# Cross attention of a fused kernel: an f16 output projection, ACT-made queries and a new order of the finishing steps

## The chip, the cores and the metric

The kernel runs on one core of one Trainium2 chip. The metric is the device time of one execution in microseconds. TensorE is called PE here, VectorE DVE, ScalarE ACT, GpSimd POOL; SyncE starts the large transfers.

## The reference, cut to what matters

Four steps run one after the other on x (4 x 512 rows of 512 numbers). The change is in the third, a cross attention with 16 heads of 32 numbers; its keys and values are the same context tensor, in 4 groups.

```python
qh = q.reshape(b, s, 4, 4, 32).transpose(0, 2, 3, 1, 4)      # q = layernorm(x)
kh = k.reshape(b, s, 4, 32).transpose(0, 2, 1, 3)            # k = v = ctx_512
scores = jnp.einsum('bghsd,bgtd->bghst', qh, kh) * scale
probs = jax.nn.softmax(scores, axis=-1)
out = jnp.einsum('bghst,bgtd->bghsd', probs, vh)
out = out.transpose(0, 3, 1, 2, 4).reshape(b, s, 512)
x = x + tanh(g) * (out @ Wc.T + bc)
```

The fourth step is a mixture of experts; its last lines gather two expert rows for each row of x and add them with weights.

## The kernel before

The program is written out by hand for each engine; every engine runs its own list in order, and semaphores tie the lists together. The third step goes over the 2048 rows in 16 tiles i of 128 rows. A tile has 16 steps s, one for each head or each (group, block of keys). In each step PE does

- `scores_t(k)` (lines 1158 and 1159, two matmuls): the transposed scores, on which ACT takes the exponential (`exps`, line 1111). Two PSUM banks serve it in turn, so `scores_t(k)` waits for `exps(k - 2)`;
- `scores(n)` (line 1144, one matmul) with n = 16 i + s + 24: the plain scores of a head one and a half tiles ahead, of which DVE takes the row maximum (`peak`, line 1008). Three banks serve it, so `scores(n)` waits for `peak(n - 3)`;
- in odd steps `values` for two earlier steps (line 1169).

POOL adds the exponentials of the heads (lines 981 and 984). Bank 7 is shared by everything else, once or twice in a tile: the transposes of the queries (`queries`, line 1134) and their copies by ACT (`qcopy`, line 1104), the sums of the exponentials (`sums`, line 1177), the transpose of the maxima (`mturn`, line 1149), which DVE spreads with `spread_max` (line 1029), and the output projection (`project`, line 1183).

The finishing steps of a tile are done during the next one. DVE takes the reciprocal of the sums (line 1036), multiplies (line 1040, into `cot`), PE projects `cot` as f32 with the f32 weights WCT, and `residual` adds the bias and x (lines 1045, 1048) and takes the statistics (line 1051). The steps at which this stands in the lists:

```python
if s == 4 and i + 3 < NT: prep(i + 3)         # DVE
if s == 5 and i: normalise(i - 1)
if s == 7 and i + 1 < NT: split(i + 1)
if s == 8 and i + 3 < NT: low(i + 3)
if s == 9 and i: residual(i - 1)
if s == 12 and i + 1 < NT: spread_max(i + 1)
```

on DVE; on PE `sums(i - 1)` at s = 5, `project(i - 1)` at s = 8 and `mturn(i + 1)` at s = 11; on ACT `high(i + 3)` at s = 5. `prep` makes the normalised queries in f32, `high` their f16 head twice (ACT, line 1097), `low` the f16 rest twice (DVE, lines 1000 and 1002). `split` cuts the 16 maxima into three bf16 parts, four small instructions (lines 1016 to 1023).

Of the kernel before, what the change touches and what calls it, by code (L numbers as in the profile page):

```python
# [50 lines left out]
def bass_flamingo(nc, x, ctx_512, g_xattn, g_ffn, Wq, Wk, gamma_raw, w_gate, w_up, w_down,  # L51
                  Wc, bc, gate_kernel, w0, w1, wo, out):
    with ExitStack() as stack:
# [110 lines left out]
        WCT = R3[:, 0:2048]  # L164
# [14 lines left out]
        cu = R1[:, 14848:15360]  # L179
# [6 lines left out]
        vo_step = sem("vo_step"); mask_set = sem("mask_set")  # L186
# [6 lines left out]
        wc_ps = sem("wc_ps"); wc_used = sem("wc_used"); x3_done = sem("x3_done")  # L193
# [48 lines left out]
        gathered = [sem(f"gathered{t}") for t in range(NT)]  # L242
# [743 lines left out]

        def dve_c(v):
            dve_ln_scale(v, 2)
            nc.vector.tensor_reduce(mask, ident[:, :].rearrange("p (q j) -> p j q", j=4), AX, ALU.add).then_inc(mask_set, 1)
            v.wait_ge(ln_ready, 3)  # L990

            def prep(i):
                v.wait_ge(qhi, i * 2)
                v.wait_ge(qlo, i * 2)
                nc.vector.tensor_scalar(cz, X[:, i * D:(i + 1) * D], rstd[:, i:i + 1], nmr[:, i:i + 1],
                                        ALU.mult, ALU.add).then_inc(cz_ready, 1)

            def low(i):
                v.wait_ge(qhi, i * 2 + 2)
                nc.vector.tensor_tensor(parts(qs, 2), heads(cz), parts(qs, 0), ALU.subtract).then_inc(qlo, 1)  # L1000
                v.wait_ge(qlo, i * 2 + 1)
                nc.vector.tensor_copy(parts(qs, 3), parts(qs, 2)).then_inc(qlo, 1)
# [30 lines left out]
            def normalise(i):  # L1033
                v.wait_ge(sum_ps, i + 1)
                v.wait_ge(onorm, i)
                nc.vector.reciprocal(rcp, bank[7]).then_inc(rs_done, 1)  # L1036
                v.wait_ge(rs_done, i + 1)
                v.wait_ge(pv_ps, (i + 1) * NH)
                v.wait_ge(wc_ps, i)
                nc.vector.tensor_tensor(cot, bank[5 + i % 2], rcp, ALU.mult).then_inc(onorm, 1)  # L1040

            def residual(i):
                v.wait_ge(wc_ps, i + 1)
                v.wait_ge(x3_done, i)
                nc.vector.tensor_tensor(cu, bank[7], BC, ALU.add).then_inc(wc_used, 1)
                v.wait_ge(wc_used, i + 1)
                xt = X[:, i * D:(i + 1) * D]
                nc.vector.scalar_tensor_tensor(out=xt, in0=cu, scalar=tg[:, 1:2], in1=xt, op0=ALU.mult,
                                               op1=ALU.add).then_inc(x3_done, 1)
                v.wait_ge(x3_done, i + 1)  # L1050
                nc.vector.bn_stats(stats[:, i * 6:(i + 1) * 6], xt).then_inc(ln_stats, 1)
# [15 lines left out]
            prep(2)  # L1067
# [3 lines left out]
            for i in range(NT):  # L1071
                for s in range(NH):
                    n = i * NH + s + LEAD
                    if n < STEPS:
                        peak(n)
                    if s == 4 and i + 3 < NT:
                        prep(i + 3)
                    if s == 5 and i:
                        normalise(i - 1)
                    if s == 7 and i + 1 < NT:  # L1080
                        split(i + 1)
                    if s == 8 and i + 3 < NT:
                        low(i + 3)
                    if s == 9 and i:
                        residual(i - 1)
                    if s == 12 and i + 1 < NT:
                        spread_max(i + 1)
            dve_ln_var(v, 3, 0)
            normalise(NT - 1)
            residual(NT - 1)  # L1090

        def act_c(act):
            def high(i):
                act.wait_ge(cz_ready, i + 1)
# [24 lines left out]
            high(2)
            for i in range(NT):  # L1120
                for s in range(NH):
                    exps(i * NH + s)
                    if s == 0 and i + 2 < NT:
                        qcopy(i + 2, 0)
                    if s == 2 and i + 2 < NT:
                        qcopy(i + 2, 1)
                    if s == 5 and i + 3 < NT:
                        high(i + 3)

        def pe_c(pe):  # L1130
            def queries(i, half):
                pe.wait_ge(qlo, i * 2 + 2)
# [47 lines left out]
            def project(i):  # L1180
                pe.wait_ge(onorm, i + 1)
                for k in range(4):
                    mm = nc.tensor.matmul(bank[7], cot[:, k * P:(k + 1) * P], WCT[:, k * D:(k + 1) * D],  # L1183
                                          start=(k == 0), stop=(k == 3))
                mm.then_inc(wc_ps, 1)
# [16 lines left out]
            for i in range(NT):  # L1202
                for s in range(NH):
# [27 lines left out]
            sums(NT - 1)  # L1231
            project(NT - 1)
# [477 lines left out]
        def pool_gather(pool):  # L1710
            pool.wait_ge(y_out[0], (NSLOT + 1) // 2 * 16)
            pool.wait_ge(y_out[1], NSLOT // 2 * 16)
            for t in range(NT):
                for k in range(2):
# [3 lines left out]
                    ).then_inc(gathered[t], 16)  # L1718
# [97 lines left out]
```

## Time and profile before

| | |
|---|---|
| median of 3 runs | 2044.66 us (2041.67 to 2046.98) |
| profiled execution, its own time | 2041.38 us |
| its span | 2039.2 us |
| PE busy | 1646.3 us, 81% |
| DVE, ACT, POOL busy | 1468.3, 1052.2, 358.2 us |
| the 16 tiles of the cross attention | from about 754 to 1132 us of the span |

Busy time of an engine says how full it is, not what holds it up. For that the time between two like instructions of neighbouring tiles is read, and the idle time in front of an instruction with what ended it. A matmul's duration in a row is modelled and reaches over the start of the next; the distance between starts is what one costs.

### The profile page before, as it was taken

What the parts mean: (1) busy time and instruction counts of PE and PEld (TensorE: products, weight loads), DVE (VectorE), ACT (ScalarE), POOL (GpSimd) and SP (SyncE); (2) the same over time, 40 slices, a digit from 0 to 9 for tenths busy, and PEclk for the clock granted to TensorE, in tenths of its full rate; (3) what the DMA queues carried; (4) which work ended last, traced back from release to release, by engine and by line L of the source; (5) the groups of instructions that cost most, each with busy time, mean ns of one, the idle gap of its engine ahead of it and who ended that gap; (6) DMA issues with size and microseconds to landing.
All of it is one profiled execution on the core that took longest, in us unless ns stands there. A gap on an engine that the chain in (4) does not pass through costs nothing.

```text
span 2039.2 us, 34497 instructions
## 1 busy us (share of the span) xinstructions
PE 1646.3 (81%) x12582; PEld 1057.4 (52%) x12582; DVE 1468.3 (72%) x2223; ACT 1052.2 (52%) x1527; POOL 358.2 (18%) x313
## 2 busy tenths in 40 slices
PE   6666665777667769999998807999999999999980
PEld 3445544533333324444443705777777777777760
DVE  3999998888888868888885553656666666666634
ACT  5899999332232235555453323556555555555520
POOL 3000000300000016666667051000000000000006
PEclk9777778878898869999999557999999999999995
DMA  9311100000000000000000066766676676766707
GB/s 355 111 42 42 42 1 27 1 0 0 0 0 0 0 1 1 2 2 1 2 2 2 0 249 222 241 218 230 223 236 228 221 240 210 237 228 224 239 35 246
DMA packets 86619, 222.38 MB, mean 109 GB/s; under 512 B 7552, under 2 KB 7808, under 8 KB 86016
## 3 DMA queue, kind: packets, MB, share of 16 engines
q1 hardware_dynamic: 80880, 204.37, 29.6%
q0 software_dynamic: 5120, 16.78, 2.4%
q8 instruction: 58, 0.95, 0.2%
q14 instruction: 33, 0.27, 0.0%
q10 hardware_dynamic: 528, 0.02, 0.0%
HBM read 184.44 MB, written 36.70 MB: 108 GB/s over the span
## 4 chain that ended last, share of the span: by engine, by line
PE 52%; DVE 6%; issue 4%; POOL 2%; ACT 0%; DMA 0%; POOLq 0%; DVEq 0%; ACTq 0%; SPq 0%
PE PS L1546 24%; PE PS L1565 12%; PE PS L1183 3%; PE PS L1169 3%; DVE R L1036 3%; PE PS L1158 2%; PE PS L1144 2%; PE PS L1159 2%; POOL R L1715 1%; PE PS L1431 1%; PE PS L1526 1%; DVE R L1008 1%; PE PS L1134 1%; PE PS L1423 1%; DVE R L1040 1%
## 5 line engine op out<-in xcount | busy, mean ns | idle before, releaser
L1546 PE MATMUL PS<-R 128*128 128x256 f16 x4416 | 499.0, 273 | 1.1 <-ACT R L1602 1.1
L1546 PEld LDWEIGHTS PS<-R 128*128 128x128 f16 x4416 | 432.1, 98 | 66.3 <-issue 1.4
L407 ACT ACTIVATE R<-R 128x512 bf16<-128x512 f32 x448 | 278.7, 710 | 12.6 <-PE PS L427 4.9
L1565 PE MATMUL PS<-R 128*128 128x512 f16 x1104 | 253.3, 379 | 0.2 <-DVE R L1675 0.2
L427 PE MATMUL PS<-R,ident_b 128*128 128x256 bf16 (+1 forms) x1056 | 175.2, 330 | 82.2 <-ACT R L407 78.2
L1253 DVE SCALAR_TENSOR_TENSOR R<-wring,R 128x1024 f16<-128x1024 f32 x184 | 221.3, 1222 | 26.7 <-ACT R L1248 24.4
L1111 ACT ACTIVATE R<-PS 128x512 f32<-128x512 f32 x256 | 151.6, 597 | 160.4 <-PE PS L1159 157.1
L852 PE MATMUL PS<-R 128*128 128x512 bf16 x512 | 145.9, 438 | 75.4 <-DVE R L788 56.1
L1008 DVE TENSOR_REDUCE R<-PS 128x1 f32<-128x512 f32 x256 | 167.4, 685 | 49.6 <-PE PS L1144 48.1
L1248 ACT ACTIVATE R<-wring 128x1024 f16<-128x1024 f32 x184 | 188.9, 1050 | 23.9 <-DMA wring<-in_L_ffn_w_kernel_dram 21.4
L1667 DVE SCALAR_TENSOR_TENSOR R<-PS,R 128x512 f32<-128x512 f32 x92 | 63.5, 690 | 166.6 <-ACT R L1615 166.6
L427 PEld LDWEIGHTS PS<-R,ident_b 128*128 128x128 bf16 x1056 | 118.5, 123 | 115.7 <-ACT R L407 89.0
L984 POOL TENSOR_TENSOR R<-R 128x512 f32<-128x512 f32 x128 | 166.1, 1298 | 25.4 <-ACT R L1111 9.0
L1715 POOL DMA_INDIRECT R<-slot_out,posi x32 | 33.4, 1044 | 764.3 <-DMA slot_out<-R 754.9
L1565 PEld LDWEIGHTS PS<-R 128*128 128x128 f16 x1104 | 107.8, 98 | 111.4 <-DVE R L1675 0.7
L1615 ACT ACTIVATE R<-PS 128x512 f32<-128x512 f32 x92 | 55.1, 599 | 201.6 <-PE PS L1546 201.6
L852 PEld LDWEIGHTS PS<-R 128*128 128x128 bf16 x512 | 52.9, 108 | 148.5 <-DVE R L788 76.7
L925 ACT ACTIVATE R<-PS 128x512 f32<-128x512 f32 x64 | 38.2, 597 | 160.7 <-PE PS L852 160.7
L1253 DVE SCALAR_TENSOR_TENSOR R<-R 128x1024 f16<-128x1024 f32 x92 | 108.5, 1219 | 4.3 <-ACT R L1248 3.0
L1144 PE MATMUL PS<-wring,R 128*128 128x512 f16 x256 | 101.5, 399 | 4.2 <-DVE R L1008 4.0
L981 POOL TENSOR_TENSOR R<-R 128x512 f32<-128x512 f32 x64 | 81.7, 1276 | 117.2 <-ACT R L1111 112.4
L1158 PE MATMUL PS<-R 128*128 128x512 bf16 x256 | 99.0, 387 | 0.4 <-ACT R L1111 0.4
(230 smaller groups left out, 2368.8 us busy)
## 6 DMA issues: line engine op xcount, KB each, us to landing
wring<-in_L_ffn_w_kernel_dram SPq DMA_DIRECT2D x138, 512.0 KB, 4.8
R<-in_L_ffn_w_kernel_dram SPq DMA_DIRECT2D x46, 512.0 KB
wring<-in_L_ffn_wo_kernel_dram SPq DMA_DIRECT2D x46, 512.0 KB, 5.3
R<-in_L_ffn_wo_kernel_dram SPq DMA_DIRECT2D x46, 512.0 KB
slot_rows<-R SPq DMA_DIRECT2D x1, 11776.0 KB, 41.4
R<-slot_rows SPq DMA_DIRECT2D x23, 512.0 KB, 4.2
slot_out<-R SPq DMA_DIRECT2D x23, 512.0 KB, 3.0
X<-in_x_dram SPq DMA_DIRECT2D x4, 1024.0 KB, 9.3
```

The costliest lines, as they stand in the source:

```text
L407: nc.scalar.activation(marks[:, j * S:(j + 1) * S], SIM[:, tile * S:(tile + 1) * S], ACT.Sign, bias=cfloat[:, tile:tile + 1], scale=-1.0). ...
L427: mm = nc.tensor.matmul(bank[4 + h % 2][:, lo * 64:hi * 64], weight, marks.rearrange("p (t m) -> p t m", m=S)[:, lo:hi, c * 64:(c + 1) * 6 ...
L852: mm = nc.tensor.matmul(bank[2 * m + n], bzt[b][:, k * P:(k + 1) * P], WGU[:, col:col + 512], start=(k == 0), stop=(k == 3))
L984: nc.gpsimd.tensor_tensor(to, to, PT[(u * 4 + c) % RINGP], ALU.add).then_inc(sx_step if c == 2 else sx_done, 1)
L1008: nc.vector.tensor_reduce(cmx[:, n % NH:n % NH + 1], bank[n % 3], AX, ALU.max).then_inc(max_done, 1)
L1111: nc.scalar.activation(PT[k % RINGP], bank[3 + k % 2], ACT.Exp, scale=QK_SCALE).then_inc(exp_done, 1)
L1144: nc.tensor.matmul(bank[n % 3], QTH[i % 3][:, h * P:(h + 1) * P], KTA[:, at:at + 512], start=True, stop=True).then_inc(s_ps, 1)
L1158: nc.tensor.matmul(to, sel[:, g * P:(g + 1) * P], RM[i % 2], start=True, stop=False)
L1248: nc.scalar.activation(chunk_place(WSL[n], c)[0], raw[c % RING], ACT.Copy, scale=WSCALE).then_inc(cut_hi, 1)
L1253: nc.vector.scalar_tensor_tensor(out=lo, in0=raw[c % RING], scalar=WSCALE, in1=hi, op0=ALU.mult, op1=ALU.subtract).then_inc(cut_lo, 1)
L1546: mm = nc.tensor.matmul(bank[2 * (j % 2) + m][:, g * SLOT:(g + 1) * SLOT], w[:, at:at + P], z[:, pz * 1024 + k * SLOT:pz * 1024 + (k + 1) ...
L1565: mm = nc.tensor.matmul(bank[6 + t], src[:, c * SLOT + t * P:c * SLOT + (t + 1) * P], w[:, at:at + D], start=(c == 0 and src is IH and pw ...
```

## The change

The projection is done with f16 numbers. The weights, times 64, are cut into an f16 head (by ACT) and an f16 rest (by DVE); so is `cot` in each tile, head by ACT (`cut_high`) and rest by DVE (`cut_low`). PE then does 12 f16 matmuls and one more that brings in the bias, in place of 4 f32 matmuls, which the trace shows as 8 records. The addition of the bias by DVE goes. The normalised queries are made by ACT straight from X in `high`, once as a doubled f16 head and once in f32; `prep` and the copy in `low` go. The reciprocal becomes a step of its own (`invert`), and all finishing steps get new places. At the end of the kernel two gathered tiles share one semaphore.

```diff
-            nc.scalar.copy(WCT, PS[:, 0:2048]).then_inc(wct_sb, 1)
+            nc.scalar.activation(WCT[0], PS[:, 0:2048], ACT.Copy, scale=WSCALE).then_inc(wct_sb, 1)
...
+        def twins(ap, n):
+            return ap.rearrange("p (h n k d) -> p n h k d", n=2, k=2, d=HD)[:, n]
+        def doubled(ap):
+            return heads(ap).unsqueeze(2).broadcast_to([P, NH, 2, HD])
...
-            def prep(i):
-                nc.vector.tensor_scalar(cz, X[:, i * D:(i + 1) * D], rstd[:, i:i + 1], nmr[:, i:i + 1],
-                                        ALU.mult, ALU.add).then_inc(cz_ready, 1)
             def low(i):
-                nc.vector.tensor_tensor(parts(qs, 2), heads(cz), parts(qs, 0), ALU.subtract).then_inc(qlo, 1)
-                nc.vector.tensor_copy(parts(qs, 3), parts(qs, 2)).then_inc(qlo, 1)
+                nc.vector.tensor_tensor(twins(qs, 1), doubled(cz), twins(qs, 0), ALU.subtract).then_inc(qlo, 1)
...
+            def cut_low(i):
+                v.wait_ge(cot_hi, i + 1)
+                nc.vector.tensor_tensor(cothl[1], cot, cothl[0], ALU.subtract).then_inc(cot_lo, 1)
             def residual(i):
                 v.wait_ge(wc_ps, i + 1)
-                nc.vector.tensor_tensor(cu, bank[7], BC, ALU.add).then_inc(wc_used, 1)
-                nc.vector.scalar_tensor_tensor(out=xt, in0=cu, scalar=tg[:, 1:2], in1=xt, op0=ALU.mult,
+                nc.vector.scalar_tensor_tensor(out=xt, in0=bank[7], scalar=coef[:, 3:4], in1=xt, op0=ALU.mult,
                                                op1=ALU.add)
...
+            nc.vector.scalar_tensor_tensor(out=WCT[1], in0=PS[:, 0:2048], scalar=WSCALE, in1=WCT[0], op0=ALU.mult,
+                                           op1=ALU.subtract).then_inc(c_set, 1)
+            nc.vector.memset(bch, 0.0).then_inc(c_set, 1)
+            nc.vector.memset(one_h, 1.0).then_inc(c_set, 1)
+            for at in (0, 32):
+                nc.vector.tensor_scalar(bch[at:at + 1], BC[at:at + 1], WSCALE, None, ALU.mult).then_inc(c_set, 1)
+            nc.vector.scalar_tensor_tensor(out=bch[32:33], in0=BC[32:33], scalar=WSCALE, in1=bch[32:33], op0=ALU.mult,
+                                           op1=ALU.subtract).then_inc(c_set, 1)
...
-                    if s == 4 and i + 3 < NT:
-                        prep(i + 3)
-                    if s == 5 and i:
+                    if s == 6 and i:
+                        invert(i - 1)
+                    if s == 9 and i:
                         normalise(i - 1)
-                    if s == 8 and i + 3 < NT:
+                    if s == 11 and i:
+                        cut_low(i - 1)
+                    if s == 11 and i + 1 < NT:
+                        spread_max(i + 1)
+                    if s == 13 and i + 3 < NT:
                         low(i + 3)
-                    if s == 9 and i:
+                    if s == 14 and i:
                         residual(i - 1)
...
+                nc.scalar.activation(twins(qs, 0), doubled(xt), ACT.Identity, bias=nmr[:, i:i + 1],
+                                     scale=rstd[:, i:i + 1]).then_inc(qhi, 1)
+                nc.scalar.activation(cz, xt, ACT.Identity, bias=nmr[:, i:i + 1],
+                                     scale=rstd[:, i:i + 1]).then_inc(cz_ready, 1)
...
+            def cut_high(i):
+                act.wait_ge(onorm, i + 1)
+                nc.scalar.copy(cothl[0], cot).then_inc(cot_hi, 1)
...
-                    if s == 5 and i + 3 < NT:
+                    if s == 10 and i:
+                        cut_high(i - 1)
+                    if s == 12 and i + 3 < NT:
                         high(i + 3)
...
+                nc.tensor.matmul(bank[7], one_h, bch, start=True, stop=False)
+                for part, w in ((0, 0), (0, 1), (1, 0)):
+                    if part:
+                        pe.wait_ge(cot_lo, i + 1)
+                    for k in range(4):
+                        mm = nc.tensor.matmul(bank[7], cothl[part][:, k * P:(k + 1) * P], WCT[w][:, k * D:(k + 1) * D],
+                                              start=False, stop=(part == 1 and k == 3))
...
-                    if s == 5 and i:
+                    if s == 4 and i:
                         sums(i - 1)
-                    if s == 8 and i:
+                    if s == 10 and i + 1 < NT:
+                        mturn(i + 1)
+                    if s == 13 and i:
                         project(i - 1)
-                    if s == 11 and i + 1 < NT:
-                        mturn(i + 1)
...
-                v.wait_ge(gathered[t], 32)
+                v.wait_ge(gathered[t // 2], 64)
```

DVE in the middle of a tile, first before, from the reciprocal on. L1040 is the multiplication, L1016 to L1023 are `split`, L1000 and L1002 `low`, L1045 begins `residual`.

```order
L1036 RECIPROCAL R<-PS 128x512 [waits onorm,sum_ps]
L1040 TENSOR_TENSOR R<-PS,R 128x512 [waits wc_ps,pv_ps,rs_done]
L1008 TENSOR_REDUCE R<-PS 128x1 [waits s_ps] x2
L1016 TENSOR_SCALAR R<-R 128x4x4 [waits mt_ps,max_done]
L1018 SCALAR_TENSOR_TENSOR R<-R 128x16 [waits mp_step]
L1021 CAST R<-R 128x4x4 [waits mp_step]
L1023 TENSOR_TENSOR R<-R 128x4x4 [waits mp_step]
L1008 TENSOR_REDUCE R<-PS 128x1 [waits mp_step,s_ps]
L1000 TENSOR_TENSOR R<-R 128x16x32 [waits qhi]
L1002 COPY R<-R 128x16x32 [waits qlo]
L1008 TENSOR_REDUCE R<-PS 128x1 [waits s_ps]
L1045 TENSOR_TENSOR R<-PS,R 128x512 [waits x3_done,wc_ps]
```

The same stretch of the changed kernel: L1037 is the reciprocal, L1017 to L1024 `split`, L1043 the multiplication, L1047 `cut_low`, L1030 `spread_max`.

```order
L1037 RECIPROCAL R<-PS 128x512 [waits onorm,sum_ps]
L1009 TENSOR_REDUCE R<-PS 128x1 [waits s_ps]
L1017 TENSOR_SCALAR R<-R 128x4x4 [waits mt_ps,max_done]
L1019 SCALAR_TENSOR_TENSOR R<-R 128x16 [waits mp_step]
L1022 CAST R<-R 128x4x4 [waits mp_step]
L1024 TENSOR_TENSOR R<-R 128x4x4 [waits mp_step]
L1009 TENSOR_REDUCE R<-PS 128x1 [waits mp_step,s_ps]
L1009 TENSOR_REDUCE R<-PS 128x1 [waits s_ps]
L1043 TENSOR_TENSOR R<-PS,R 128x512 [waits cot_lo,pv_ps,rs_done]
L1009 TENSOR_REDUCE R<-PS 128x1 [waits s_ps] x2
L1047 TENSOR_TENSOR R<-R 128x512 [waits cot_hi]
L1030 TENSOR_TENSOR R<-PS,R 128x512 [waits st_ps,mt_ps]
```

Between the reciprocal and the multiplication there now stand three maxima and `split`; before they stood next to each other, and `low` and `residual` have moved further back.

PE of the changed kernel around step 10: L1188 and L1189 are `scores_t`, L1174 `scores`, L1179 `mturn`.

```order
L1189 MATMUL PS<-R,wring 128x512
L1174 MATMUL PS<-wring,R 128x512 [waits max_done,qt_sb]
L1179 MATMUL PS<-ident_b,R 128x128 [waits mp_step,rs_done]
L1188 MATMUL PS<-R 128x512 [waits exp_done,rm_done]
L1189 MATMUL PS<-R,wring 128x512
L1174 MATMUL PS<-wring,R 128x512 [waits max_done,qt_sb]
```

PE around step 13 of the changed kernel, where L1199 is `values`, L1212 the bias matmul and L1217 the projection:

```order
L1199 MATMUL PS<-R,C 32x128 [waits exp_done]
L1199 MATMUL PS<-R,C 32x128 x3
L1199 MATMUL PS<-R,C 32x128 [waits exp_done]
L1199 MATMUL PS<-R,C 32x128 x3
L1212 MATMUL PS<-R 128x512 [waits cot_hi,rm_done]
L1217 MATMUL PS<-R 128x512 x8
L1217 MATMUL PS<-R 128x512 [waits cot_lo]
L1217 MATMUL PS<-R 128x512 x3
L1188 MATMUL PS<-R 128x512 [waits exp_done,rm_done]
L1189 MATMUL PS<-R,wring 128x512
```

Before, the projection stood in step 8, right behind `scores`:

```order
L1158 MATMUL PS<-R 128x512 [waits exp_done,rm_done]
L1159 MATMUL PS<-R,wring 128x512
L1144 MATMUL PS<-wring,R 128x512 [waits max_done,qt_sb]
L1183 MATMUL PS<-R 128x512 [waits onorm]
L1183 MATMUL PS<-R 128x512 x3
L1158 MATMUL PS<-R 128x512 [waits exp_done,rm_done]
L1159 MATMUL PS<-R,wring 128x512
```

The projection has moved five steps back, and `mturn` one step forward. ACT of the changed kernel in one tile, from step 3 to step 15: L1131 is `exps`, L1136 `cut_high`, L1114 and L1116 `high`.

```order
L1131 ACTIVATE R<-PS 128x512 [waits sx_done,pv_ps,st_ps] x8
L1136 CAST R<-R 128x512 [waits wc_ps,onorm]
L1131 ACTIVATE R<-PS 128x512 [waits sx_done,pv_ps,st_ps] x2
L1114 ACTIVATE R<-X,nmr,rstd 128x16x64 [waits qt_ps,qlo]
L1116 ACTIVATE R<-X,nmr,rstd 128x512
L1131 ACTIVATE R<-PS 128x512 [waits sx_done,pv_ps,st_ps] x4
```

In the old list no ACT instruction waits for `onorm`; now `cut_high` does, and the exponentials of steps 11 and later stand behind it.

## Rows read from the trace of the kernel before

**Rows 1.** Timeline of one tile: start us, us, engine, line, what [idle before, releaser]

```profile
855.89 3.70 PE L1183 MATMUL PS<-R 128*128 128x512 f32 x8 [1.48 <-DVE R L1040]
...
859.42 0.38 PE L1158 MATMUL PS<-R 128*128 128x512 bf16 x1
...
864.89 0.39 PE L1158 MATMUL PS<-R 128*128 128x512 bf16 x1
...
866.87 0.39 PE L1158 MATMUL PS<-R 128*128 128x512 bf16 x1
...
867.31 0.38 PE L1144 MATMUL PS<-wring,R 128*128 128x512 f16 x1
...
867.73 0.69 DVE L1008 TENSOR_REDUCE R<-PS 128x1 f32<-128x512 f32 x1 [0.28 <-PE PS L1144]
...
873.58 1.04 PE L1177 MATMUL PS<-R,ones 128*32 128x512 f32 x8
...
874.55 0.39 PE L1158 MATMUL PS<-R 128*128 128x512 bf16 x1
...
874.68 3.36 DVE L1036 RECIPROCAL R<-PS 128x512 f32<-128x512 f32 x1
...
876.97 0.38 PE L1144 MATMUL PS<-wring,R 128*128 128x512 f16 x1
...
878.82 3.70 PE L1183 MATMUL PS<-R 128*128 128x512 f32 x8 [1.47 <-DVE R L1040]
...
880.00 0.17 DVE L1016 TENSOR_SCALAR R<-R 128x16 bf16<-128x16 f32 x1
...
880.90 0.69 DVE L1008 TENSOR_REDUCE R<-PS 128x1 f32<-128x512 f32 x1
```

**Rows 2.** Groups by line and shape, 720 to 1140 us: busy, mean ns | idle before

```profile
L1008 DVE TENSOR_REDUCE R<-PS 128x1 f32<-128x512 f32 x256 | 167.4, 685 | 49.6 <-PE PS L1144 48.1
...
L984 POOL TENSOR_TENSOR R<-R 128x512 f32<-128x512 f32 x128 | 166.1, 1298 | 25.4 <-ACT R L1111 9.0 <-POOL R L981 0.4
...
L1111 ACT ACTIVATE R<-PS 128x512 f32<-128x512 f32 x256 | 151.6, 597 | 160.4 <-PE PS L1159 157.1
...
L1036 DVE RECIPROCAL R<-PS 128x512 f32<-128x512 f32 x16 | 53.7, 3357 | 15.7 <-PE PS L1177 15.7
...
L1097 ACT CAST R<-R 128x512 f16<-128x512 f32 x32 | 18.2, 617 | 16.5 <-DVE R L995 16.5
...
L1048 DVE SCALAR_TENSOR_TENSOR X<-R,tg,X 128x512 f32<-128x512 f32 x16 | 14.6, 914 | 0.6
...
L1000 DVE TENSOR_TENSOR R<-R 128x512 f16<-128x512 f32 x16 | 11.3, 704 | 1.2 <-ACT R L1097 1.2
```

**Rows 3.** Busy us per stretch: PE, PEld, DVE, ACT, POOL, then granted clock

```profile
787.09:1062.29 275.20, 257.51 (x2509) 115.80 (x2509) 233.38 (x348) 148.00 (x238) 185.88 (x144) 1.00 0.01 2
...
1100.00:1103.40 3.40, 1.29 (x19) 0.49 (x18) 3.33 (x2) 1.47 (x3) 3.09 (x3) 1.00 0.00 0
...
1103.40:1106.00 2.60, 2.58 (x4) 1.16 (x5) 0.00 (x0) 0.00 (x0) 2.33 (x2) 0.69 0.00 0
```

**Rows 4.** A group of the page, and the answer on line 909 (ns min/median/max)

```profile
L1253 DVE SCALAR_TENSOR_TENSOR R<-wring,R 128x1024 f16<-128x1024 f32 x184 | 221.3, 1222 | 26.7 <-ACT R L1248 24.4
...
L909 ACT ACTIVATE R<-X,nmr,rstd x16: 804/814/815, 406.6 to 668.8; 128x512 f32 x12, 128x512 f32<-128x512 f32 x4
```

**Rows 5.** Timeline, last finishing step of the first query tile

```profile
731.41 0.29 DVE L1002 COPY R<-R 128x512 f16<-128x512 f16 x1
```

**Rows 6.** Timeline, the last two projections and the last gathered tiles

```profile
1103.42 5.40 PE L1183 MATMUL PS<-R 128*128 128x512 f32 x8 [2.12 <-DVE R L1040]
...
1124.80 5.40 PE L1183 MATMUL PS<-R 128*128 128x512 f32 x8 [4.20 <-DVE R L1040]
...
2031.49 0.75 DVE L1724 SCALAR_TENSOR_TENSOR X<-R,wts,X 128x512 f32<-128x512 f32 x1 [0.59 <-DMA R<-slot_out,posi]
...
2032.95 0.75 DVE L1724 SCALAR_TENSOR_TENSOR X<-R,wts,X 128x512 f32<-128x512 f32 x1
```

More of the change, by code:

```diff
@@ L163, in bass_flamingo @@
         STEPS = NT * NH
-        WCT = R3[:, 0:2048]
+        WCT = [R3[:, 1024 * n:1024 * n + 1024].bitcast(F16) for n in range(2)]
         BC = R3[:, 2048:2560]
@@ L178, in bass_flamingo @@
         cot = R1[:, 14336:14848]
-        cu = R1[:, 14848:15360]
+        cothl = [R1[:, 14848 + 256 * n:15104 + 256 * n].bitcast(F16) for n in range(2)]
+        bch = WCR[:, 1024:1280].bitcast(F16)
+        one_h = WCR[:, 1280:1344].bitcast(F16)
         rcp = R1[:, 15360:15872]
@@ L241, in bass_flamingo @@
         y_act = sem("y_act"); y_dve = sem("y_dve"); y_out = [sem(f"y_out{n}") for n in range(2)]
-        gathered = [sem(f"gathered{t}") for t in range(NT)]
+        gathered = [sem(f"gathered{t}") for t in range(NT // 2)]
         half_added = sem("half_added"); x4_done = sem("x4_done")
@@ L1081, in dve_c @@
                         split(i + 1)
-                    if s == 8 and i + 3 < NT:
+                    if s == 11 and i:
[3 more added lines that the diff above has]
+                    if s == 13 and i + 3 < NT:
                         low(i + 3)
-                    if s == 9 and i:
+                    if s == 14 and i:
                         residual(i - 1)
-                    if s == 12 and i + 1 < NT:
-                        spread_max(i + 1)
             dve_ln_var(v, 3, 0)
+            invert(NT - 1)
             normalise(NT - 1)
+            cut_low(NT - 1)
             residual(NT - 1)
@@ L1093, in high @@
             def high(i):
-                act.wait_ge(cz_ready, i + 1)
+                act.wait_ge(qlo, i)
                 act.wait_ge(qt_ps, i * 2)
-                for n in (0, 1):
-                    nc.scalar.copy(parts(qs, n), heads(cz)).then_inc(qhi, 1)
+                xt = X[:, i * D:(i + 1) * D]
+                nc.scalar.activation(twins(qs, 0), doubled(xt), ACT.Identity, bias=nmr[:, i:i + 1],
+                                     scale=rstd[:, i:i + 1]).then_inc(qhi, 1)
+                nc.scalar.activation(cz, xt, ACT.Identity, bias=nmr[:, i:i + 1],
+                                     scale=rstd[:, i:i + 1]).then_inc(cz_ready, 1)
             def qcopy(i, half):
@@ L1180, in project @@
             def project(i):
[L1181 to L1184, printed above, removed]
+                pe.wait_ge(cot_hi, i + 1)
+                nc.tensor.matmul(bank[7], one_h, bch, start=True, stop=False)
[5 more added lines that the diff above has]
+                                              start=False, stop=(part == 1 and k == 3))
                 mm.then_inc(wc_ps, 1)
@@ L1717, in pool_gather @@
                         in_offset=bass.IndirectOffsetOnAxis(ap=posi[:, k * NT + t:k * NT + t + 1], axis=0)
-                    ).then_inc(gathered[t], 16)
+                    ).then_inc(gathered[t // 2], 16)
         def dve_combine(v):
```

55 lines of the change are left out of this document (34 added, 21 removed).

## The prediction, written before the changed kernel ran

> **What bounds the kernel now.** I read the shares of the page first, then the stretch of the 16 tiles by windows, then one tile in the timeline. From 787 to 1062 us PE is busy 257.5 of 275.2 us at the full clock, DVE 233.4, POOL 185.9 and ACT 148.0 [rows 3]. So PE's list sets the pace, and DVE is close enough behind to hold it up. The timeline shows where it does. One tile is the distance between two projections: 878.82 - 855.89 = 22.93 us [rows 1]. PE's last matmul before the projection starts at 876.97 and costs 0.22, so PE is free at 877.19 and stands until 878.82: 1.63 us, for the multiplication that follows the reciprocal. The projection costs 859.42 - 855.89 = 3.53 us. All the rest is work that runs at PE's own pace: two steps with their `values` take 866.87 - 864.89 = 1.98 us [rows 1], some 0.66 for an even step and 1.32 for an odd one.
>
> **What the edits cost in themselves.**
> The projection: 13 f16 matmuls of 512 columns. One costs 0.22 us (two steps' six such matmuls and the `values` make the 1.98), so 2.80 us against 3.53: 0.73 less in each tile.
> DVE loses `prep` and the copy, and the bias addition; `low` grows from 0.70 [rows 2] to about 1.22, the price of 1024 elements with f16 output [rows 4], and `cut_low` adds about 0.70. DVE's sum falls by some 0.8 us a tile, which matters only where PE waits for it.
> ACT: `high` was two casts of 0.62 [rows 2]. It becomes a 512-element activation with scale and bias from memory, 0.81 [rows 4], and a doubled one, between 1.0 (per element) and 1.6 (twice 0.81), and `cut_high` adds 0.62. I take 2.0 us for `high`. It stands behind `exps` of step 12 and is hidden by the projection of step 13; without that cover it would hold up PE by about 1 us.
> With the old wait gone and nothing in its place a tile would take 22.93 - 1.63 - 0.73 = 20.57, and 0.1 more since `sums` now breaks into the stream of steps once more: 20.7 us.
>
> **What is late next.** I follow one tile, with time 0 at the start of step 5 on PE. The lags: a maximum starts 0.42 after its `scores` (867.31 to 867.73), independent maxima follow each other every 0.61, the reciprocal takes 3.36, `split` with the gap behind it 0.90 (880.00 to 880.90) [rows 1]; the exponential takes 0.60 [rows 2] and starts 0.42 after the second matmul of its step; PE starts about 0.1 after what it waited for.
> Steps 6 to 10 start at 1.32, 1.98, 3.30, 3.96 and 5.28. `peak` of step 6 starts at 2.17, the reciprocal at 2.78 and ends at 6.14; `peak` of step 7 runs from 6.06 to 6.75.
> First wait: `scores` of step 10 needs that peak (three banks). It would start at 5.72 and starts at 6.88: 1.16 us.
> Second wait: `mturn` stands right behind it and needs `split`, 6.79 to 7.65. It runs at 7.75; step 11 starts at 7.81, and its `scores` needs the peak of step 8, which comes behind `split` and ends at 8.38. It starts at 8.51 instead of 7.60: 0.91 us.
> Third wait: the multiplication stands behind the peak of step 9 and runs from 8.91 to 9.60. ACT has finished the exponential of step 10 at 6.5 and is held by `cut_high` until 9.65; the exponential of step 11 runs from 10.2 to 10.8. `scores_t` of step 13 needs it: 10.88 instead of 10.05, 0.83 us.
> The projection can then start at 12.2. Its own conditions are in time: `cut_low` 10.74 to 11.44, `spread_max` to 12.04. So there is no fourth wait, but the margin is 0.1 us.
> Sum: 20.7 + 1.16 + 0.91 + 0.83 = 23.6 against 22.93. The three new waits, 2.9 us, replace one of 1.63, and eat the 0.73 too: 0.6 us more in each of the 13 tiles from 1 to 13, +8.
>
> **The ends.** Before the first tile DVE now cuts the weights (2048 elements from PSUM, 2 x 1.22 [rows 4]), two memsets, four small instructions and a row of some 2.5 us together, and `low(0)` takes 1.22 in place of 0.99. The first queries could be transposed at 731.70 [rows 5], now at about 734.7: +3.0. Later `prep(2)` is missing between the maxima, -0.5, and `low(1)` is longer, +0.3. Together +2.8.
> In tiles 14 and 15 there are no more plain scores, so DVE is idle. In tile 15 the wait of 2.12 goes, and the projection that took 5.40 at a lowered clock [rows 6] costs 2.8 to 4.5. In tile 14 the old wait (1.5) goes but `mturn`, now in step 10, waits about 2.4 for `split`. I take -4.7 for both, between -6 and 0.
> The last projection: `cut_high` adds 0.65, the bias addition goes (-0.7), 13 matmuls in place of 5.40 us at a mixed clock save 0 to 1.5. I take -1.1.
> The gathered tiles: tile 14's two additions start at 2031.49 and tile 15's at 2032.95 without a wait [rows 6]. With one semaphore for both, tile 14 waits for tile 15's rows: 0 to 1.46 later, +1.0.
> Sum: +8 +2.8 -4.7 -1.1 +1.0 = +6. The profiled execution took 2041.4, so 2047.4; it lies 3.3 under the median of the runs shown, by which it would be 2050.7. I forecast 2049, between them.
>
> **Where a page of the skill would have it otherwise.** `low` and `cut_low` both read two operands from SBUF while POOL adds. The row for the old `low` (same kind) has a mean of 0.70 over 16 beside a POOL that is busy two thirds of the time; the addition to x at line 1048 has 0.91 [rows 2] where the like instruction without POOL takes 0.75 [rows 6]. So the rows show 0 to 0.2 us. The Trainium skill, page "SBUF — State Buffer", section "Who interferes with whom", says that such an instruction and a GpSimd one that reads SBUF exclude each other, the later one blocked in full; by that rule, `low` rows near 0.7 should be rare. The trace does not agree.
>
> **The rivals.**
> Port (slower, 0.06): `cut_low` waits for a whole POOL addition, 1.30 [rows 2]. With the margin of 0.1, `spread_max` and the projection come 1.2 later in 13 tiles: +15.6, 2065. Against it stand the rows just named. It decides from 0.1 us of delay on.
> Clock (slower, 0.20): the granted clock stayed at 1.00 with one gap of 1.63 in a tile, but fell to 0.69 after a stretch in which PE was busy only 1.29 of 3.40 us, ending in a gap of 2.12 [rows 3, 6]. In the changed tile, from 5.3 to 8.8, PE would have 1.4 us of work in 3.5. If the clock falls (the full level is 2.4 GHz, the other 1.2), the price is about that of the old projection, 5.40 against 3.70, 1.7 us: 13 tiles give +22, 2071, a third of them +7. Against it: no single gap is longer than 1.2. The Trainium skill, page "TensorE: Matmul & The Clock Gate", section "A second HAM failure mode: psum-queue depth-cycling", tells of a kernel that loses the clock by frequent short gaps.
> Cover (faster, 0.20): the three waits are shorter than, because PE's list runs ahead further than I see or the multiplication comes earlier. Without any of them: 13 x 2.9 = 38 less, 2011. Without one: 12 less, 2037. For it: DVE has less work than before and its gaps fall elsewhere. Against it: each wait follows from a bank count and a place in a list.
> Likeliest (0.48): as worked out. Its own range is 2042 to 2056, half of it over +0.3%. The rest (0.06) is a mixture that ends near zero.
> 0.3%, 6 us, is about what a measurement of this kernel can tell from no change. Faster: 0.20, the cover rival. Within: 0.24 + 0.01 + 0.06 = 0.31. Slower: 0.24 + 0.19 + 0.06 = 0.49. The range of 8 in 10 takes in the clock rival nearly whole and half of the cover rival: 2028 to 2072.
>
> **What would show it in the new profile.** Step by step: the distance between two projections in the middle tiles (23.6; 20.7 if covered); PE idle of about 1.2 before `scores` of step 10, of 0.6 before `mturn`, 0.3 before the next `scores` and 0.8 before `scores_t` of step 13; ACT idle of about 3 us before `cut_high`; no wait before the bias matmul; a projection of 2.8; the granted clock 1.00 in all middle tiles; the first transposes 3 us later. I am wrong if the middle tiles are under 22.5 or over 24.5 us, or if the ends cost or give more than 5 us beyond the sum.

## The result, and the profile after

Changed: 2072.92 us, median of 4 runs (2072.38 to 2077.09). Before, with one more run: 2044.81 (2041.67 to 2046.98). The ratio is 1.0143, 95% interval 1.0124 to 1.0162: slower by 28 us where +4 was forecast, and just outside the range. The profiled execution took 2072.38 us, 31.0 more than that of before.

The page of the changed kernel; the last row gives, as the other groups do, busy us, mean ns of one, idle before:
```profile
span 2070.6 us, 34595 instructions
...
L1009 DVE TENSOR_REDUCE R<-PS 128x1 f32<-128x512 f32 x256 | 167.0, 681 | 80.5 <-PE PS L1174 79.0
```
The maxima cost what they did in [rows 2], but DVE now idles 80.5 us ahead of them instead of 49.6, for `scores` that PE issues late.

To find where the time went I measure tiles from the first matmul of one `sums` to the next. Before, each of the first twelve such distances is 22.93 us. After, three of them read (PE, PEld, DVE, ACT and POOL busy, granted clock):
```profile
861.44:887.65 26.21, 23.05 (x212) 10.00 (x215) 19.54 (x27) 13.62 (x22) 16.28 (x12) 0.87 0.00 1
887.65:912.79 25.14, 22.33 (x212) 9.68 (x214) 19.52 (x27) 13.62 (x22) 16.29 (x12) 0.93 0.01 2
912.79:937.24 24.45, 20.74 (x212) 9.25 (x215) 19.42 (x27) 13.52 (x22) 16.29 (x12) 1.00 0.01 1
```
So there are two losses. Even a tile at the full clock takes 24.44 (24.45 in the last row), not 23.6. And eight of the twelve show a mean clock under 1.00, which it was throughout in [rows 3]. The twelve add up to 300.9 against 275.2: +25.8. The first `sums` is 3.25 late (785.09 against 781.84), of which 1.5 had arisen ahead of the changed part; the last three distances give +0.4, the stretch from the last `sums` to the routing of the experts gives -1.8, the feed-forward stretch +2.0 and the gathered tiles +1.7. That is 31.3, the whole difference of the two traces.

What a clean tile looks like, in the timeline around the three predicted waits:
```profile
919.30 0.38 PE L1189 MATMUL PS<-R,wring 128*128 128x512 f16 x1
...
920.51 0.17 DVE L1017 TENSOR_SCALAR R<-R 128x16 bf16<-128x16 f32 x1
920.63 0.38 PE L1174 MATMUL PS<-wring,R 128*128 128x512 f16 x1 [0.95 <-DVE R L1009]
920.72 0.17 DVE L1019 SCALAR_TENSOR_TENSOR R<-R 128x16 f32<-128x16 f32 x1
920.76 1.26 POOL L986 TENSOR_TENSOR R<-R 128x512 f32<-128x512 f32 x1
920.93 1.12 DVE L1022 CAST R<-R 128x16 bf16<-128x16 f32 x1
922.09 0.17 DVE L1024 TENSOR_TENSOR R<-R 128x16 bf16<-128x16 f32 x1
...
922.41 0.22 PE L1179 MATMUL PS<-ident_b,R 128*128 128x128 bf16 x1 [1.41 <-DVE R L1024]
...
922.75 0.38 PE L1189 MATMUL PS<-R,wring 128*128 128x512 f16 x1
...
923.21 0.38 PE L1174 MATMUL PS<-wring,R 128*128 128x512 f16 x1
...
923.57 0.68 DVE L1043 TENSOR_TENSOR R<-PS,R 128x512 f32<-128x512 f32 x1
...
924.29 0.62 ACT L1136 CAST R<-R 128x512 f16<-128x512 f32 x1 [3.97 <-DVE R L1043]
...
924.53 0.38 PE L1174 MATMUL PS<-wring,R 128*128 128x512 f16 x1
...
925.37 0.68 DVE L1047 TENSOR_TENSOR R<-R 128x512 f16<-128x512 f32 x1
925.48 1.71 POOL L986 TENSOR_TENSOR R<-R 128x512 f32<-128x512 f32 x1 [3.46 <-ACT R L1131]
925.55 0.38 PE L1188 MATMUL PS<-R 128*128 128x512 bf16 x1 [0.64 <-ACT R L1131]
...
926.86 0.39 PE L1212 MATMUL PS<-R 128*128 128x512 f16 x1
927.09 2.75 PE L1217 MATMUL PS<-R 128*128 128x512 f16 x12
...
929.68 0.38 PE L1188 MATMUL PS<-R 128*128 128x512 bf16 x1
```
The three waits are where they were forecast. In brackets the rows give 0.95 before `scores`, 1.41 before `mturn` and 0.64 before `scores_t` of step 13; these count from the modelled end of the matmul in front. Counted as in the prediction, from 0.22 us after its start, they are 920.63 - 919.52 = 1.11, then 1.56 and another 0.24 before the next `scores`, and 0.80, against 1.16, 0.91 and 0.83. Without them the tile is 24.44 - 3.71 = 20.73, where 20.7 was forecast: only the second wait is off. The projection costs 929.68 - 926.86 = 2.82. What is out of line is one instruction of `split`: L1022, a cast of 16 numbers a partition, takes 1.12 us in place of 0.17. It begins 0.17 after an addition of POOL and ends at 922.05, where that addition does (922.02). `mturn` and all behind it come 0.95 later. In before's tile POOL was resting there, from 878.57 to 883.66:
```profile
877.31 1.26 POOL L984 TENSOR_TENSOR R<-R 128x512 f32<-128x512 f32 x1
...
880.41 0.17 DVE L1021 CAST R<-R 128x16 bf16<-128x16 f32 x1
...
882.99 0.60 ACT L1111 ACTIVATE R<-PS 128x512 f32<-128x512 f32 x1 [5.22 <-PE PS L1159]
...
883.66 1.27 POOL L981 TENSOR_TENSOR R<-R 128x512 f32<-128x512 f32 x1 [5.09 <-ACT R L1111]
```
PE's wait and its long projection in step 8 had starved ACT (idle 5.22), and ACT had starved POOL (5.09), just while DVE did `split`. All 16 casts, after and before (ns min/median/max):
```profile
L1022 DVE CAST R<-R x16: 174/1124/1171, 751.0 to 1118.2; 128x16 bf16<-128x16 f32 x16
```
```profile
L1021 DVE CAST R<-R x16: 174/174/1176, 746.4 to 1085.9; 128x16 bf16<-128x16 f32 x16
```
The second loss, in the tile of 26.21 us, cut at the points where PE's work changes:
```profile
862.65:868.25 5.60, 5.44 (x64) 2.35 (x63) 4.32 (x3) 2.99 (x5) 4.25 (x5) 1.00 0.00 0
868.25:870.65 2.40, 0.45 (x2) 0.10 (x1) 2.30 (x5) 0.60 (x1) 2.26 (x2) 0.95 0.00 0
870.65:877.05 6.40, 5.66 (x41) 2.27 (x42) 5.79 (x11) 3.51 (x6) 1.71 (x2) 0.50 0.00 0
877.05:887.10 10.05, 9.76 (x102) 4.92 (x97) 6.42 (x10) 5.74 (x10) 6.45 (x5) 0.99 0.01 2
```
PE is busy 0.45 of 2.40 us at the first two waits, and the clock is at 0.50, its lower level, for the 6.40 us behind them. A tile with a fall costs 0.5 to 1.8 us more than a clean one; over the twelve this is 300.9 - 12 x 24.44 = 7.6.

### The profile page after: what moved, and what is told of

It reads as the page before. It is cut to its first block, busy times and chain, and to the rows that moved or that the text cites. A ratio compares the mean times of both kernels' runs of the same rounds, so it can differ in the third digit from the quotient of the medians.

```text
span 2070.6 us, 34595 instructions
## 1 busy us (share of the span) xinstructions
PE 1643.3 (79%) x12589; PEld 1052.3 (51%) x12662; DVE 1470.1 (71%) x2198; ACT 1071.4 (52%) x1543; POOL 370.4 (18%) x313
## 4 chain that ended last, share of the span: by engine, by line
PE 57%; DVE 21%; issue 10%; ACT 6%; DMA 2%; POOL 2%; DVEq 1%; SPq 0%; ACTq 0%; POOLq 0%
PE PS L1591 23%; PE PS L1610 11%; ACT R L409 4%; PE PS L854 2%; PE PS L1199 2%; PE PS L1189 2%; DMA wring<-in_L_ffn_w_gate_dram 2%; PE PS L1174 2%; PE PS L1188 2%; PE PS L1217 2%; DVE R L772 2%; DVE R L757 2%; DVE R L767 2%; DVE R L1009 2%; PE PS L429 2%
## 5 line engine op out<-in xcount | busy, mean ns | idle before, releaser
L409 ACT ACTIVATE R<-R 128x512 bf16<-128x512 f32 x448 | 278.7, 709 | 11.9 <-PE PS L429 4.7
L429 PE MATMUL PS<-R,ident_b 128*128 128x256 bf16 (+1 forms) x1056 | 170.7, 324 | 85.7 <-ACT R L409 81.7
L1009 DVE TENSOR_REDUCE R<-PS 128x1 f32<-128x512 f32 x256 | 167.0, 681 | 80.5 <-PE PS L1174 79.0
L1131 ACT ACTIVATE R<-PS 128x512 f32<-128x512 f32 x256 | 151.2, 597 | 122.5 <-PE PS L1189 120.1
L854 PE MATMUL PS<-R 128*128 128x512 bf16 x495 | 143.1, 439 | 78.0 <-DVE R L790 58.0
L1293 ACT ACTIVATE R<-wring 128x1024 f16<-128x1024 f32 x184 | 188.9, 1050 | 23.8 <-DMA wring<-in_L_ffn_w_kernel_dram 21.3
L986 POOL TENSOR_TENSOR R<-R 128x512 f32<-128x512 f32 x128 | 168.3, 1315 | 81.1 <-ACT R L1131 66.4
L1174 PE MATMUL PS<-wring,R 128*128 128x512 f16 x256 | 106.8, 420 | 14.5 <-DVE R L1009 13.7
L1189 PE MATMUL PS<-R,wring 128*128 128x512 f16 x256 | 102.9, 402 | 8.3 <-issue 6.2
L983 POOL TENSOR_TENSOR R<-R 128x512 f32<-128x512 f32 x64 | 89.4, 1397 | 79.4 <-ACT R L1131 76.4
```

Source lines behind the costliest of these rows:

```text
L409: nc.scalar.activation(marks[:, j * S:(j + 1) * S], SIM[:, tile * S:(tile + 1) * S], ACT.Sign, bias=cfloat[:, tile:tile + 1], scale=-1.0). ...
L429: mm = nc.tensor.matmul(bank[4 + h % 2][:, lo * 64:hi * 64], weight, marks.rearrange("p (t m) -> p t m", m=S)[:, lo:hi, c * 64:(c + 1) * 6 ...
L854: mm = nc.tensor.matmul(bank[2 * m + n], bzt[b][:, k * P:(k + 1) * P], WGU[:, col:col + 512], start=(k == 0), stop=(k == 3))
L986: nc.gpsimd.tensor_tensor(to, to, PT[(u * 4 + c) % RINGP], ALU.add).then_inc(sx_step if c == 2 else sx_done, 1)
L1009: nc.vector.tensor_reduce(cmx[:, n % NH:n % NH + 1], bank[n % 3], AX, ALU.max).then_inc(max_done, 1)
L1174: nc.tensor.matmul(bank[n % 3], QTH[i % 3][:, h * P:(h + 1) * P], KTA[:, at:at + 512], start=True, stop=True).then_inc(s_ps, 1)
```

## The experiments

Theory P: a POOL addition blocks the small cast of `split`, and the clock falls because of the gap that this makes. Rival O: the new places are to blame by their waits alone. Rival F: the f16 projection and its cuts are to blame, wherever they stand. Each run is compared with before on the same chip (median 2044.32 for e1 to e4, 2043.71 for e5 to e8). The tile is the distance between two `sums`, and the last column is that of the twelve middle ones.

| run | us | ratio (95%) | tile, clock |
|---|---|---|---|
| after | 2072.92 | 1.0143 (1.0124 to 1.0162) | 24.44 clean, 8 with clock falls |
| e1_cast | 2070.60 | 1.0131 (1.0111 to 1.0152) | 24.44 clean, 7 with falls |
| e2_places_only | 2080.01 | 1.0173 (1.0155 to 1.0192) | 24.86 clean, 10 with falls |
| e3_f16_only | 2060.23 | 1.0077 (1.0060 to 1.0094) | 22.79 clean, 8 with falls |
| e4_late_cut | 2061.89 | 1.0085 (1.0067 to 1.0104) | 23.92, 2 with falls |
| e5_pool_waits | 2058.95 | 1.0074 (1.0057 to 1.0090) | 24.37 and once 23.50, none |
| e8_fill_gap | 2047.77 | 1.0018 (1.0009 to 1.0028) | 22.79, none |
| e6_before_ln_exp | 2029.21 | 0.9927 (0.9910 to 0.9943) | 22.38, none |
| e7_after_ln_exp | 2019.16 | 0.9884 (0.9865 to 0.9902) | 21.52, none |

**e1_cast**: the changed kernel, with the cast written in another form.
```diff
-                nc.vector.tensor_copy(part(1), r)
+                nc.vector.scalar_tensor_tensor(out=part(1), in0=r, scalar=1.0, in1=r, op0=ALU.mult, op1=ALU.max)
```


> The changed kernel, with the cast in the middle of split (16 numbers, f32 to bf16) issued as a scalar_tensor_tensor that gives the same numbers. Theory A (my account after the result: three queue waits in steps 10 to 13, a cast that is blocked by POOL's addition, and clock falls that follow from the gaps): the 1.12 us of the cast fall to 0.17, undisturbed middle tiles fall from 24.4 to about 23.5 us, and the kernel is 11 to 19 us faster than the changed one, 2054 to 2062 us, the more the fewer tiles lose the clock. Theory B (the loss is the clock alone, the slow cast lies beside other work): less than 3 us faster than the changed kernel.

Measured 2070.60, no clear gain. A miss, and the row says why:
```profile
L1022 DVE SCALAR_TENSOR_TENSOR R<-R x16: 175/1124/1173, 751.3 to 1115.6; 128x16 bf16<-128x16 f32 x16
```
The new form is held up by the same 0.95 us, so the run did not take away what it was to take away. It shows only that both forms are hit.

**e2_places_only**: the old f32 arithmetic (`prep`, `residual`, the 8 f32 matmuls) in the new places.
```diff
-                    if s == 5 and i:
-                        normalise(i - 1)
+                    if s == 6 and i:
+                        invert(i - 1)
+                    if s == 9 and i:
+                        normalise(i - 1)
...
-                    if s == 8 and i:
-                        project(i - 1)
+                    if s == 13 and i:
+                        project(i - 1)
```


> The kernel before with nothing but the new places of the finishing steps (reciprocal in step 6, multiplication in 9, projection in 13, mturn in 10, sums in 4); the projection stays f32 and the queries are made as before. Theory A: the first two waits (1.16 and 0.91 us) and the blocked cast (0.95) appear, the third (exponential behind cut_high) does not, the old wait of 1.63 goes: 22.93 - 1.63 + 3.0 + 0.1 = 24.4 us a tile, 19 us over the kernel before, more if the clock falls: 2060 to 2075. Theory C (the f16 projection and the ACT work cost the time, the places do not): within 6 us of the kernel before.

Measured 2080.01, worse than either kernel and above the 2060 to 2075 expected. The cast has a median of 1124 ns here too, and PE's waits of 0.95 before `scores` and 1.41 before `mturn` are those of the changed kernel. A clean tile takes 24.86, not 24.4: the projection waits another 0.43 for `spread_max`, which was not expected. So the new places by themselves bring the blocked cast and the clock falls; f16 arithmetic is not needed for it.

**e3_f16_only**: the new arithmetic in the old places.
```diff
-                    if s == 6 and i:
-                        invert(i - 1)
-                    if s == 9 and i:
-                        normalise(i - 1)
+                    if s == 5 and i:
+                        invert(i - 1)
+                        normalise(i - 1)
+                    if s == 6 and i:
+                        cut_low(i - 1)
...
-                    if s == 10 and i:
+                    if s == 8 and i:
                         cut_high(i - 1)
...
-                    if s == 13 and i:
+                    if s == 8 and i:
                         project(i - 1)
```


> The changed kernel with all finishing steps at the old places: f16 projection and queries made by ACT, reciprocal and multiplication together in step 5, projection in step 8, cut_high between them. Theory A: the projection is 0.73 us shorter, cut_high puts 0.65 into the chain in front of it, so a tile takes 22.8 to 22.9; the start is 3 us later; 2042 to 2050, no different from the kernel before. Theory C: near the changed kernel, 2065 to 2075.

Measured 2060.23, 12.7 us under the changed kernel, but above the 2042 to 2050 of theory A and below the range of theory C: a miss for both. The cast takes 174 ns, at most 176. The clean tile is 22.79 as expected, but it is rare (the projections below are one of a clean tile and one of a lowered tile):
```profile
857.74:880.53 22.79, 20.20 (x219) 9.40 (x217) 18.83 (x28) 13.63 (x23) 15.23 (x13) 1.00 0.00 1
880.53:905.01 24.48, 21.63 (x218) 9.84 (x218) 19.02 (x28) 13.64 (x23) 15.24 (x13) 0.93 0.01 2
...
863.73 0.38 PE L1211 MATMUL PS<-R 128*128 128x512 f16 x1 [2.22 <-ACT R L1135]
863.94 2.75 PE L1216 MATMUL PS<-R 128*128 128x512 f16 x12
...
886.74 4.44 PE L1216 MATMUL PS<-R 128*128 128x512 f16 x12
```
Two tiles in three lose 1.7 us by the clock. The projection now waits 2.22 us for `cut_high`, where it waited 1.48 for the multiplication [rows 1]. The wait is the same in the tiles that keep the clock, so the rows alone do not show that it causes the falls; the next run tests that. If it does, there is a second price that needs no POOL: the f16 arithmetic makes a gap longer and the clock pays.

**e8_fill_gap**: e3 with one `scores` matmul of step 8 issued nine times into the same bank, the result unchanged. This is 1.7 us more work for PE in each tile, in the gap.
```diff
-                        scores(k + LEAD)
+                        scores(k + LEAD, 9 if s == 8 and i else 1)
```


> e3_f16_only with the scores matmul of step 8 issued nine times into the same bank with the same result, so that PE works through 1.7 us of the 2.3 us in which it waited for cut_high. Nothing else changes. Theory E (in e3_f16_only 8 tiles of 12 take 1.7 us more because the granted clock falls after that gap): all middle tiles take 22.8 us at clock 1.00 and the kernel takes 2044 to 2049, some 13 us less than e3_f16_only although PE does more. Rival (the 24.45 us tiles have another cause): 2060 or more.

Measured 2047.77 (10 runs): 12.5 faster than e3 by more work, 11.9 when each is taken against its own before. One tile, and the filled gap in it:
```profile
855.23:878.03 22.80, 22.31 (x231) 10.20 (x227) 18.84 (x28) 13.65 (x23) 15.26 (x13) 1.00 0.00 1
...
858.62 2.11 PE L1174 MATMUL PS<-wring,R 128*128 128x512 f16 x9
861.22 0.38 PE L1213 MATMUL PS<-R 128*128 128x512 f16 x1 [0.49 <-ACT R L1135]
```
The wait shrinks to 0.49, the projection starts no later, and all twelve tiles are at 1.00. Idling itself cost nothing here; only the clock did.

**e4_late_cut**: e1 with `cut_high` in step 12, `high` and `cut_low` in step 13.
```diff
-                    if s == 10 and i:
+                    if s == 12 and i:
                         cut_high(i - 1)
...
-                    if s == 11 and i:
+                    if s == 13 and i:
                         cut_low(i - 1)
```


> As e1_cast, and cut_high moved from behind the exponential of step 10 to behind that of step 12, high one step and cut_low two steps later, so that no exponential stands behind the wait for the multiplication. Theory A: the third wait, 0.83 us, goes: 22.7 us a tile and 2043 to 2052 in all, 8 to 12 us faster than e1_cast. Theory B: as e1_cast within 3 us.

Measured 2061.89. Its own figure was missed with e1's, but it is 8.7 under e1, which is what the third wait and its clock share were to bring. Ten of twelve tiles take 23.9 at the full clock with the cast still blocked (median 1123 ns). So `cut_high` ahead of the exponentials cost 0.5 a tile, less than the 0.8 expected, and helped to bring the clock down.

**e5_pool_waits**: the changed kernel, with one addition of POOL held until `split` is through.
```diff
+                        if g == 1 and c == 3 and i and i + 1 < NT:
+                            pool.wait_ge(mp_step, (i + 2) * 4)
```


> The changed kernel; in each tile POOL starts its sixth addition only when split is through, so that no addition of POOL lies beside the four small instructions of split. e1_cast has shown that another instruction with its operands in SBUF stands for 1.12 us in the same place. Theory A (the instruction waits for POOL's addition to end): it takes 0.17 to 0.24, undisturbed tiles fall from 24.44 to about 23.5, and the kernel takes 2058 to 2065. Theory D (the place in the chain costs 1.1 us whatever POOL does): it stays at 1.12 and the tile at 24.4 or more.

Measured 2058.95, 14 under the changed kernel (9 between the profiled executions, of which this was e5's longest). The time is within what was expected, but not by the way expected: eleven of twelve tiles take 24.37 and not 23.5, and over the twelve tiles 7.6 of the 9.4 us gained are the clock. The cast (here line 1024) first, then `cut_low` (line 1049), `low` (line 1005), and two tiles:
```profile
L1024 DVE CAST R<-R x16: 174/174/1172, 751.7 to 1108.9; 128x16 bf16<-128x16 f32 x16
...
L1049 DVE TENSOR_TENSOR R<-R x16: 680/1708/1716, 797.4 to 1143.8; 128x512 f16<-128x512 f32 x16
...
L1005 DVE TENSOR_TENSOR R<-R x16: 1211/1896/1898, 735.5 to 1068.0; 128x1024 f16<-128x1024 f32 x16
...
870.41 2.95 POOL L988 TENSOR_TENSOR R<-R 128x512 f32<-128x512 f32 x2
870.52 1.72 DVE L1049 TENSOR_TENSOR R<-R 128x512 f16<-128x512 f32 x1
...
872.89 0.39 PE L1214 MATMUL PS<-R 128*128 128x512 f16 x1 [0.81 <-DVE R L1032]
...
891.10 0.38 PE L1176 MATMUL PS<-wring,R 128*128 128x512 f16 x1 [0.95 <-DVE R L1011]
891.93 0.22 PE L1181 MATMUL PS<-ident_b,R 128*128 128x128 bf16 x1 [0.46 <-DVE R L1026]
...
894.89 0.68 DVE L1049 TENSOR_TENSOR R<-R 128x512 f16<-128x512 f32 x1
895.07 3.04 POOL L988 TENSOR_TENSOR R<-R 128x512 f32<-128x512 f32 x2 [0.43 <-ACT R L1133]
```
The cast is free and the clock stays at 1.00 in all twelve tiles: the blocked cast had brought down the clock as well. But POOL now begins 0.11 us ahead of `cut_low`, which takes 1.72, and the projection waits 0.81. In one tile of twelve DVE begins first, by 0.18; there `cut_low` takes 0.68, POOL's two additions take 3.04 (2.69 undisturbed), and the tile takes 23.50. `low` is blocked there still (1.85), but PE waits for nothing behind it. That is the hand value of 23.6, seen once.

**e6_before_ln_exp and e7_after_ln_exp**: the reciprocal as exp(-ln(x)) on ACT instead of DVE's instruction of 3.36 us, in before and in the changed kernel, with `normalise` in step 6 and the casts moved to suit. The edit in e7:
```diff
+            def invert(i):
+                act.wait_ge(sum_ps, i + 1)
+                act.wait_ge(onorm, i)
+                nc.scalar.activation(rcp, bank[7], ACT.Ln).then_inc(rs_done, 1)
+                act.wait_ge(rs_done, 2 * i + 1)
+                nc.scalar.activation(rcp, rcp, ACT.Exp, scale=-1.0).then_inc(rs_done, 1)
```


> The kernel before with the reciprocal taken from DVE: ACT makes it as exp(-ln(sum)) in step 5, with one table set that holds both functions; multiplication in step 6, high and low a few steps later. Theory A (DVE's 3.36 us in front of the projection make the wait of 1.63 us): the wait goes, 21.3 us a tile, and with a shorter tail 2014 to 2024. Rival (ACT's 1.3 us in the middle of the exponentials hold PE up as much): 2035 or more.

> The changed kernel with the reciprocal as exp(-ln(sum)) on ACT in step 4, multiplication in step 6, cut_high in step 8, cut_low in 9. Theory A: the reciprocal on DVE starts all three waits; without it a tile takes 20.7 us, or up to 21.6 where the blocked cast still shows, with the clock at 1.00, and the kernel takes 2008 to 2022. Rival (f16 projection and ACT queries are slower of themselves): no better than e6_before_ln_exp by more than 0 us, or worse.

Measured 2029.21 and 2019.16. e6 missed, between its two ranges: 22.38 a tile, not 21.3. Its cast has a median of 1170 ns, blocked now that `split` meets POOL there as well, but PE waits for nothing behind it. By the trace, what costs the tile its 1.1 us is the second half of `low`, moved to step 10: a copy that took 0.29 in before takes 1.24 beside POOL's additions, and the one wait of PE in each of the twelve tiles is for the maximum behind it:
```profile
862.80 1.24 DVE L1002 COPY R<-R 128x512 f16<-128x512 f16 x1
...
864.79 0.38 PE L1153 MATMUL PS<-wring,R 128*128 128x512 f16 x1 [0.99 <-DVE R L1008]
```
e7 came out as expected and beats both kernels. One tile, and the two activations:
```profile
871.22:892.74 21.52, 21.13 (x216) 9.25 (x215) 16.67 (x26) 14.63 (x24) 16.11 (x12) 1.00 0.01 2
...
872.35 0.60 ACT L1135 ACTIVATE R<-PS 128x512 f32<-128x512 f32 x1 [0.64 <-PE PS L1211]
872.98 0.63 ACT L1137 ACTIVATE R<-R 128x512 f32<-128x512 f32 x1
...
877.13 1.17 DVE L1022 CAST R<-R 128x16 bf16<-128x16 f32 x1
...
878.66 0.22 PE L1183 MATMUL PS<-ident_b,R 128*128 128x128 bf16 x1 [0.31 <-DVE R L1024]
```
The cast is blocked still (1.17), but with the reciprocal gone from DVE it costs PE 0.31 and not 1.41. Counted by starts, `mturn` comes 0.47 late in this tile and the next `scores` 0.24, so some 0.7 us a tile is left to gain by order. Between these two versions, without DVE's reciprocal, f16 arithmetic with the new places is worth 10 us (2029.2 to 2019.2).

Rival O falls short: with the new waits and the cast free, e5's tile takes 23.50 at the full clock, 0.57 of the 1.51 us that a clean tile of the changed kernel takes over before's. Rival F is not needed for the changed kernel's loss, as e2 shows, but holds for f16 in the old places (e3, e8). Theory P stands for the cast, and for the clock with one addition: the third wait takes part, for without it (e4) ten of twelve tiles keep the clock though the cast is blocked.

## Why the prediction was wrong

**The step that failed** is the judgement on POOL's additions: "So the rows show 0 to 0.2 us", and with it "the Trainium skill ... The trace does not agree". The rows (`low` with a mean of 0.70) were right, but they did not bear on the question: in before's tile `low` and `split` fall into the 5.1 us in which POOL rests, shown above. That mean proves only that the two hardly met there (the longest cast of before took 1.18). The second wait was therefore worked out with `split` from 6.79 to 7.65, 0.86 long; it is 1.75 long (920.51 to 922.26). This is 0.94 us in each tile (24.44 - 23.50, the latter seen in one tile), 11 of the 28 us. What the Trainium skill says on the page "SBUF — State Buffer", section "Who interferes with whom", holds here in both directions: the instruction that begins second is blocked in full (cast 1.12 behind POOL, ending 0.03 after it; in e5 `cut_low` 1.72 when 0.11 behind, 0.68 when 0.18 ahead). The same section counts casts among the instructions that can contend; I had applied it to `low` and `cut_low` alone, and priced it for `cut_low` at 0.06.

**Clock**: put at 0.20 and told as a rival. It came true, at 7.6 us over the middle tiles. That this is near the "a third of them +7" is luck: eight tiles fell and not four, at 0.96 us each on average and not 1.7. And the cause was not only the three waits. e5 shows that without the blocked cast they keep the full clock, and e4 that without the third wait most tiles do. The price of 1.7 us fits e3's 24.48 - 22.79. The range had its upper end at the clock rival alone; here the blocked cast and the clock came together.

**The hand value** of 23.6: confirmed by the one tile of e5 in which neither the cast nor `cut_low` is blocked, 23.50. Of its terms, the waits of 1.16, 0.91 and 0.83 measure there, counted as in the prediction, 1.11, 0.61 + 0.24 and 0.80, and what is left is 20.74 for the 20.7. In the changed kernel the projection 2.80 is 2.82; `high` 2.0 is 2.04; `low` 1.22 is 1.22; `cut_low` 0.70 is 0.68. Twelve tiles at 23.50 would have been +6.8, near the +8 of the sum for thirteen.

**The margin of 0.1** before the projection, named in the port rival: real. In e5 `cut_low` takes 1.04 longer and each such tile is 0.87 longer than the free one; the rival's 1.2 was too much.

**The ends**: first transposes +3.0 forecast, 736.12 - 731.76 = 4.36 measured, of which 1.55 had arisen ahead of the changed part (the mask reduction starts at 729.83 in place of 728.28), so 2.8. By the first `sums` 1.7 of it is left, where +2.8 was forecast; why stays open. The last three distances were forecast at -4.1 (+0.6 for tile 13, -4.7 for tiles 14 and 15) and yield +0.4: wrong by 4.5. They are +2.0, +2.7 and -4.3. In the first two the cast is blocked as well (1.13 and 1.12) and the clock is 0.93 and 0.92; in tile 14 `mturn` waits 3.17 where I had 2.4. Tail -1.1, measured -1.8. Gather +1.0, measured +1.7. The 2.0 in the feed-forward stretch, which the change does not touch, stays unexplained.

**The sum as it came**, over the twelve middle tiles: 6.8 (order as worked out) + 11.3 (cast, 12 x 0.94) + 7.6 (clock) = 25.7, measured 25.8. The total is measured; how it splits between the first two terms rests on the one tile of 23.50.

**Cover** (0.20, faster): not seen; each of the three waits showed.

## What to carry to other kernels

A row in which an instruction ran undisturbed says nothing on contention unless the other engine was working at that very time: look at what the other engine did in that window, and ask whether the change moves the two together. In a small chain that everything waits for, the delay here was set by the length of the other engine's instruction, not by its own. And a saving that leaves a gap in PE's work may be taken back by the clock; make the late operand early (here the reciprocal, off DVE), and if that can't be had, filling the gap is better than leaving it.

## What the runs showed of the hardware that I had not expected

A DVE cast of 16 elements a partition went from 0.17 to 1.12 us behind a POOL addition of 1.26, and a two-operand instruction on the same 16 elements did the same (e1). An f16 copy of 512 elements went from 0.29 to 1.24 (e6). POOL is delayed too when DVE is first (1.27 to 1.71 beside `cut_low`). PE given 1.7 us more matmuls in each tile made the kernel some 12 us faster (e3 to e8). The same waits gave the lower clock in some tiles and not in others of one kernel (24.44 and 26.21 after, two in three in e3); what decides between them stays open. The reciprocal of 128x512 took 3.35 us on DVE and 0.60 + 0.63 on ACT as a logarithm and an exponential.
